# Two context attentions: a GpSimd addition in front of the softmax sums' product, and the heads' addition on VectorE

## The chip, the cores and the metric

The kernel runs on one core of one Trainium2 chip. The metric is the device time of one launch in microseconds (us), the median over runs. Engines are named as the profile names them: PE is TensorE's matmul, PEld its weight load, DVE is VectorE, ACT is ScalarE, POOL is GpSimd, SP is SyncE.

## The reference

The program is a four-layer network on `x` of 32 batches x 32 tokens x 128 features. Each layer adds a cross attention, an attention and a feed-forward part to `x`, all in float32. The change touches the cross attentions of layers 1 and 3, which look at a context of 257 tokens per batch with 16 heads of 8 features. Layer 3 is the plainer one:

```python
def _L3_xattn_ref(q, k, v, Wq, b_q, Wk, b_k, Wv, b_v, Wo, b_o):
    H, DH = 16, 8
    Q = (q @ Wq + b_q).reshape(B, Tq, H, DH)      # 32 x 32 queries
    K = (k @ Wk + b_k).reshape(B, Tk, H, DH)      # 32 x 257 keys
    V = (v @ Wv + b_v).reshape(B, Tk, H, DH)
    scores = jnp.einsum('bthd,bshd->bhts', Q, K) / jnp.sqrt(jnp.float32(DH))
    P = jax.nn.softmax(scores, axis=-1)
    out = jnp.einsum('bhts,bshd->bthd', P, V).reshape(B, Tq, D)
    return out @ Wo + b_o
```

Layer 1 has the same shape with a tanh on queries and keys, a temperature, and a mask over the keys.

## The kernel before, in words

Both attentions share one set of functions; a prefix `n` ("l1x" or "l3x") picks the semaphores. A batch `b` (0 to 31) is the unit of work. Its 257 keys are two chunks of 128 and one last key that is treated apart for all batches at once.

After the keys and values of all batches are projected, the engines run one loop over `i`, each in its own written-out order (`ctx_tensor`, `ctx_scalar`, `ctx_vector`, `ctx_gpsimd`). Within block `i` TensorE computes:

- `turned_tensor(i)`: the scores of batch i with keys on the partitions (L1075), the mask (L1080, layer 1 alone) and the subtracted maxima (L1083). ScalarE then takes the exponential of all 1024 columns into `PTX`, two buffers (`turned_scalar`, L1091);
- in every fourth block (i = 3, 7, ..., 27) `turn_tensor` (L1058), which turns the maxima of four batches. It waits for GpSimd's split of these maxima (`parts_gpsimd`, semaphore `_pt`) and for the maximum of batch i + 5 (`_mx`). VectorE copies the result (`turn_vector`, L1062);
- `values_tensor(i - 1)`: the probabilities times the values (L1105, read from `TURNS`) and the probabilities times ones (L1105, read from `CST`), which gives the softmax sums. Each is 4 groups of heads x 2 key chunks, 8 matmuls, which the profile counts as 16;
- `scores_tensor(i + 6)`: the scores of batch i + 6 with queries on the partitions (L1024 mask, L1027), for their maxima. It waits for the maximum of batch i + 5. VectorE takes the maxima (`scores_vector`, L1033).

The output of `values_tensor` holds each head's columns in blocks, of which only the matching ones count. After every second batch VectorE multiplies 128 x 512 PSUM values by a 0/1 pattern into `OUTS` (`values_vector`, L1114), and GpSimd adds the four heads' blocks in two steps (`values_gpsimd`, L1122 and L1124) into rows 3 (values) and 4 (sums) of `SCRATCH`. In VectorE's order `values_vector` stands behind `scores_vector(i + 5)` at even i, and the next thing behind it is `scores_vector(i + 6)`. GpSimd also spreads the queries of four batches at i = 5, 9, 13, 17 (`spread_gpsimd`, L1131), and at i = 30 and 31 multiplies the last key's probabilities with its values (`last_gpsimd`, L1174, semaphore `_tl`). At the end `finish_vector` runs four times, on a quarter of the tokens each: it adds the last key's part (L1181, L1183), takes the reciprocal (L1185) and multiplies (L1187). Its second addition waits for `_tl`.

The same pattern of a multiplication followed by two VectorE reductions over heads 32 columns apart already stands in the kernel's small attentions (`block_take`, L449 and L454).

Of the kernel before, what the change touches and what calls it, by code (L numbers as in the profile page):

```python
# [19 lines left out]
HB = 512  # L20
# [106 lines left out]
for _name, _block in constant_blocks().items():  # L127
# [55 lines left out]
    "ctx_c3": [("l1x_c3", 128), ("l2x_c3", 64), ("l3x_c3", 128)],  # L183
    **{"ctx_" + s: [("l1x_" + s, n), ("l3x_" + s, n)] for s, n in (
        ("k", B), ("kev", B), ("kv", B), ("vev", B), ("vl", 1), ("vlc", 1), ("q0", 2), ("qb", 8), ("a", B), ("mx", B),
        ("pt", 8), ("tu", 8), ("ng", 8), ("st", B), ("ex", B), ("od", B), ("fx", 16), ("yo", 16), ("pr", 1), ("nt", 1),
        ("ls", 2), ("el", 2), ("tl", 2), ("att", 4))},
}
FAMILY = {}
# [7 lines left out]
def build(nc, io):  # L197
    ctx = ExitStack()
    with ctx:
        def sb(name, shape, dt=F32):  # L200
            return ctx.enter_context(nc.sbuf_tensor(name, shape, dt))
# [15 lines left out]
        ps = ctx.enter_context(nc.psum_tensor("ps", [P, 8, HB], F32))
# [5 lines left out]
        SCRATCH = sb("SCRATCH", [P, 6, T])  # L223
# [55 lines left out]
        PX = sb("PX", [P, 2, 4, KEYS])  # L279
# [675 lines left out]
        CB = sb("CB", [P, RING, KEYS])  # L955
        VALL = part_of_turns(0, "p (b c) -> p b c", b=B, c=2 * P)
        PTX = sb("PTX", [P, 2, 2, HB])
# [1 line left out]
        RX = sb("RX", [P, 2, P])  # L959
        NEGMAX, NEGROW = RX[:, 0, :], RX[:, 1, :]  # L960
        OUTS = PX[:].rearrange("p r g k -> p (r g k)")[:, 0:2 * HB].rearrange("p (r c) -> p r c", r=2)
        SUMS = PX[:].rearrange("p r g k -> p (r g k)")[:, 2 * HB:3 * HB].rearrange("p (r c) -> p r c", r=2)
        QUADS = sb("QUADS", [P, 4, P], BF16)
        ROWS = sb("ROWS", [P, 8, P], BF16)
        MAXP = sb("MAXP", [P, 2, P], BF16)
# [2 lines left out]
        LEFTQ = sb("LEFTQ", [P, 16])  # L968
        MASKL = sb("MASKL", [Q, P], BF16)
        VLF = sb("VLF", [P, B])  # L970
        BO = sb("BO", [P, 1])

        def ctx_loads(sp, n):
# [33 lines left out]
        def last_vector(dve, n, bo):  # L1007
            dve.wait_ge(sem(n + "_vl"), since(n + "_vl", 1))
            dve.tensor_copy(VLF[:], ps[:, 4, 0:B])
            dve.tensor_tensor(BO[:], ps[:, 4, B:B + 1], vec(bo), ALU.add)  # L1010
            dve.drain().then_inc(sem(n + "_vlc"), 1)
# [81 lines left out]
        def values_tensor(pe, n, b):  # L1093
            m, s = b // 2, b % 2 * P
            bank = 6 + m % 2
            pe.wait_ge(sem(n + "_ex"), since(n + "_ex", b + 1))
            if b == 0:
                pe.wait_ge(sem(n + "_vev"), since(n + "_vev", B))
            if b % 2 == 0 and m >= 2:
                pe.wait_ge(sem(n + "_fx"), since(n + "_fx", m - 1))  # L1100
            for x in range(2):
                for c in range(2):
                    for g in range(4):
                        lhs = VALL[:, b, c * P + 32 * g:c * P + 32 * g + 32] if x == 0 else cst("ones")[:, 0:32]
                        i = pe.matmul(ps[32 * g:32 * g + 32, bank, 2 * x * P + s:2 * x * P + s + P], lhs,  # L1105
                                      PTX[:, b % 2, g // 2, c * 2 * P + g % 2 * P:c * 2 * P + g % 2 * P + P],
                                      start=(s == 0 and x == 0 and c == 0), stop=(c == 1), skip_group_check=True)
            i.then_inc(sem(n + "_od"), 1)

        def values_vector(dve, n, m):  # L1110
            dve.wait_ge(sem(n + "_od"), since(n + "_od", 2 * m + 2))
            if m >= 2:
                dve.wait_ge(sem(n + "_yo"), since(n + "_yo", m - 1))
            dve.tensor_tensor(OUTS[:, m % 2, :].rearrange("p (x c) -> p x c", x=4),  # L1114
                              ps[:, 6 + m % 2, :].rearrange("p (x c) -> p x c", x=4),
                              over(cst("in_four"), 1, 4), ALU.mult).then_inc(sem(n + "_fx"), 1)

        def values_gpsimd(pool, n, m):
            pool.wait_ge(sem(n + "_fx"), since(n + "_fx", m + 1))
            four = OUTS[:, m % 2, :].rearrange("p (x h c) -> p x h c", x=4, h=4)  # L1120
            two = SUMS[:, m % 2, :].rearrange("p (x h c) -> p x h c", x=4, h=2)
            pool.tensor_tensor(two, four[:, :, 0:2], four[:, :, 2:4], ALU.add)  # L1122
            pool.drain()
            pool.tensor_tensor(SCRATCH[:, 3:5, 2 * m * Q:(2 * m + 2) * Q].rearrange("p x (b q) -> p x b q", b=2),  # L1124
                               two[:, :, 0].rearrange("p (x b) q -> p x b q", x=2),
                               two[:, :, 1].rearrange("p (x b) q -> p x b q", x=2), ALU.add).then_inc(sem(n + "_yo"), 1)

        def spread_gpsimd(pool, n, t):
            if t >= 4:
# [42 lines left out]
        def last_gpsimd(pool, n, h):  # L1172
            pool.wait_ge(sem(n + "_el"), since(n + "_el", h + 1))
            pool.tensor_tensor(half(A1, h).rearrange("p (b q) -> p b q", q=Q), half(A5, h).rearrange("p (b q) -> p b q", q=Q),  # L1174
                               over(VLF[:, 16 * h:16 * h + 16], 2, Q), ALU.mult).then_inc(sem(n + "_tl"), 1)

        def finish_vector(dve, n, x):
            c = slice(2 * P * x, 2 * P * (x + 1))
            dve.wait_ge(sem(n + "_el"), since(n + "_el", x // 2 + 1))
            dve.wait_ge(sem(n + "_yo"), since(n + "_yo", 4 * x + 4))  # L1180
            dve.tensor_tensor(A4[:, c], A4[:, c], A5[:, c], ALU.add)  # L1181
            dve.wait_ge(sem(n + "_tl"), since(n + "_tl", x // 2 + 1))
            dve.tensor_tensor(A3[:, c], A3[:, c], A1[:, c], ALU.add)  # L1183
            dve.drain()
            dve.reciprocal(A4[:, c], A4[:, c])  # L1185
            dve.drain()
            dve.tensor_tensor(A2[:, c], A3[:, c], A4[:, c], ALU.mult).then_inc(sem(n + "_att"), 1)  # L1187
# [53 lines left out]
        def ctx_gpsimd(pool, n):  # L1241
            pool.wait_ge(sem(n + "_q0"), since(n + "_q0", 2))
            spread_gpsimd(pool, n, 0)
            spread_gpsimd(pool, n, 1)
            parts_gpsimd(pool, n, 0)
            spread_gpsimd(pool, n, 2)
            spread_gpsimd(pool, n, 3)
            product_gpsimd(pool, n)
            for i in range(B + 2):
                if i % 4 == 2 and i + 2 < B:  # L1250
                    parts_gpsimd(pool, n, (i + 2) // 4)
                if i >= 3 and i % 2 == 1:
                    values_gpsimd(pool, n, (i - 3) // 2)
                if i % 4 == 1 and 4 <= (i + 11) // 4 < NT and i >= 5:
                    spread_gpsimd(pool, n, (i + 11) // 4)
                if i in (30, 31):
                    last_gpsimd(pool, n, i - 30)
# [1089 lines left out]
```

## Time and profile before

| | |
|---|---|
| median of 3 runs | 1236.0 us (1231.91 to 1236.95) |
| profiled execution, its time | 1242.69 us |
| its span, first to last instruction | 1240.9 us |
| busy: PE, PEld | 944.3 us (76%), 580.7 us (47%) |
| busy: DVE, ACT, POOL | 638.9 us (51%), 328.5 us (26%), 200.0 us (16%) |
| loop of layer 1's attention | about 338.75 to 453 us of the span |
| loop of layer 3's attention | about 896 to 997 us of the span |

Busy time is the sum over one engine's instructions; a wait shows as the idle time in front of an instruction, with the instruction that ended it. The profiled execution took 6.7 us more than the median of the runs, so differences are worked out inside the profiled one and then set against the median.

### The profile page before, as it was taken

What the parts mean: (1) busy time and instruction counts of PE and PEld (TensorE: products, weight loads), DVE (VectorE), ACT (ScalarE), POOL (GpSimd) and SP (SyncE); (2) the same over time, 40 slices, a digit from 0 to 9 for tenths busy, and PEclk for the clock granted to TensorE, in tenths of its full rate; (3) what the DMA queues carried; (4) which work ended last, traced back from release to release, by engine and by line L of the source; (5) the groups of instructions that cost most, each with busy time, mean ns of one, the idle gap of its engine ahead of it and who ended that gap; (6) DMA issues with size and microseconds to landing.
All of it is one profiled execution on the core that took longest, in us unless ns stands there. A gap on an engine that the chain in (4) does not pass through costs nothing.

```text
span 1240.9 us, 20614 instructions
## 1 busy us (share of the span) xinstructions
PE 944.3 (76%) x8684; PEld 580.7 (47%) x8686; DVE 638.9 (51%) x968; ACT 328.5 (26%) x522; POOL 200.0 (16%) x247
## 2 busy tenths in 40 slices
PE   6172479999899976756789444879899965299998
PEld 3132344336655645634556234676666633144443
DVE  3956568224544456464443776213655456941333
ACT  3130016433332221022222211103333322135331
POOL 3003207440334210000000300000343303000000
PEclk8575559999999986566555656869999976569999
DMA  5040000002200003000122000241200030000000
GB/s 185 1 140 1 2 1 1 1 0 60 61 2 2 3 1 135 1 1 1 37 100 68 1 2 0 86 135 53 68 2 3 2 138 1 1 18 0 1 1 17
DMA packets 25016, 41.36 MB, mean 33 GB/s; under 512 B 5696, under 2 KB 16859, under 8 KB 24671
## 3 DMA queue, kind: packets, MB, share of 16 engines
q1 hardware_dynamic: 24927, 40.07, 9.9%
q8 instruction: 68, 1.11, 0.4%
q14 instruction: 21, 0.17, 0.0%
HBM read 39.54 MB, written 0.52 MB: 32 GB/s over the span
## 4 chain that ended last, share of the span: by engine, by line
PE 62%; DVE 19%; issue 6%; DVEq 6%; ACT 3%; DMA 2%; POOL 1%; POOLq 0%; ACTq 0%; SPq 0%
PE ps L2089 5%; PE ps L2113 5%; PE ps L1075 5%; PE ps L1105 5%; PE ps L382 3%; PE ps L824 3%; PE ps L796 3%; PE ps L802 3%; PE ps L1027 2%; PE ps L1586 2%; PE ps L303 2%; PE ps L336 2%; DVE SCRATCH L454 2%; PE ps L988 2%; PE ps L992 2%
## 5 line engine op out<-in xcount | busy, mean ns | idle before, releaser
L398 POOL TENSOR_TENSOR SHARED<-SCRATCH,CST 128x512 f32<-128x512 f32 x40 | 52.7, 1354 | 381.1 <-DVEq L1745 239.4
L1033 DVE TENSOR_REDUCE RX<-ps 128x4 f32<-128x1028 f32 x64 | 78.6, 1229 | 52.8 <-PE ps L1027 52.8
L1091 ACT ACTIVATE PTX<-ps 128x1024 f32<-128x1024 f32 x64 | 65.5, 1024 | 140.8 <-PE ps L1083 140.8
L430 PE MATMUL ps<-SHARED,TOK 32*32 32x128 f32 (+1 forms) x1280 | 30.0, 392 | 80.8 <-DVE SHARED L449 67.6
L2198 DVE TENSOR_TENSOR SHARED<-SHARED,ps 128x512 f32<-128x512 f32 x64 | 39.0, 683 | 84.6 <-PE ps L2104 84.6
L416 PE MATMUL ps<-SHARED,SCRATCH 32*32 32x128 f32 x1280 | 29.6, 400 | 63.0 <-DVE SCRATCH L684 19.5
L1075 PE MATMUL ps<-SHARED 64*128 64x256 f32 x512 | 72.6, 402 | 1.7 <-ACT PTX L1091 1.7
L348 ACT ACTIVATE SCRATCH<-SCRATCH 128x512 f32<-128x512 f32 x28 | 17.6, 630 | 208.2 <-DVE SCRATCH L358 208.2
L1131 POOL TENSOR_TENSOR SHARED<-SCRATCH,CST 128x1024 f32<-128x1024 f32 x16 | 31.8, 1996 | 223.9 <-DVE SCRATCH L2006 175.9
L2154 ACT ACTIVATE SHARED<-ps,BIAS 128x512 f32<-128x512 f32 x72 | 49.3, 687 | 67.3 <-PE ps L2089 67.3
L943 POOL TENSOR_TENSOR SHARED<-SCRATCH 128x512 f32<-128x512 f32 x36 | 49.8, 1406 | 92.7 <-ACT SCRATCH L864 92.7
L2089 PE MATMUL ps<-XN,TURNS 128*128 128x512 f32 x128 | 64.0, 629 | 0.0
L430 PEld LDWEIGHTS ps<-SHARED,TOK 32*32 32x32 f32 x1280 | 20.6, 136 | 88.9 <-issue 56.3
L2113 PE MATMUL ps<-SHARED,TURNS 128*128 128x512 f32 x128 | 60.1, 595 | 0.0
L1075 PEld LDWEIGHTS ps<-SHARED 64*128 64x128 f32 x512 | 44.7, 186 | 24.0 <-issue 21.3
L416 PEld LDWEIGHTS ps<-SHARED,SCRATCH 32*32 32x32 f32 x1280 | 19.3, 132 | 72.2 <-issue 57.5
L1114 DVE TENSOR_TENSOR PX<-ps,CST 128x512 f32<-128x512 f32 x32 | 22.1, 691 | 51.6 <-PE ps L1105 51.6
L303 PEld LDWEIGHTS ps<-CST,SCRATCH 128*128 128x128 f32 x256 | 38.2, 232 | 20.3 <-ACT SCRATCH L348 18.4
L931 DVE TENSOR_TENSOR SHARED<-SHARED,ps 128x512 f32<-128x512 f32 x32 | 20.6, 684 | 52.2 <-PE ps L815 52.2
L1027 PE MATMUL ps<-SHARED 32*128 32x257 f32 x512 | 42.4, 401 | 2.5 <-DVE RX L1033 1.6
L303 PE MATMUL ps<-CST,SCRATCH 128*128 128x1 f32 (+2 forms) x256 | 39.3, 283 | 6.5 <-ACT SCRATCH L348 6.0
L1001 DVE COPY TURNS<-ps 128x256 f32<-128x256 f32 x64 | 27.1, 423 | 30.8 <-PE ps L992 30.8
(444 smaller groups left out, 1910.4 us busy)
## 6 DMA issues: line engine op xcount, KB each, us to landing
CB<-in_ctx SPq DMA_DIRECT2D x64, 128.5 KB, 2.2
TURNS<-in_l2f_w SPq DMA_DIRECT2D x32, 256.0 KB, 3.7
TURNS<-in_ctx SPq DMA_DIRECT2D x8, 514.0 KB, 3.8
TURNS<-in_ctx_tok SPq DMA_DIRECT2D x8, 512.0 KB, 4.7
TURNS<-in_l3f_w SPq DMA_DIRECT2D x1, 3584.0 KB, 13.9
TURNS<-in_l0f_w SPq DMA_DIRECT2D x2, 1536.0 KB, 9.7
CST<-in_constants SPq DMA_DIRECT2D x1, 1805.5 KB
WTS<-in_weights SPq DMA_DIRECT2D x1, 1792.0 KB, 13.8
```

What stands on the lines that cost most here:

```text
L303: m = pe.matmul(ps[:, banks[0] + h, t * k:(t + 1) * k], half(sq, h)[:, t * P:(t + 1) * P], column, start=True, stop=True)
L398: pool.tensor_tensor(MASKED[:, 4 * t:4 * t + 4, :].rearrange("p b (h q) -> p b h q", h=4), over(tile4(src, t), 2, 4), over(cst("in_four"). ...
L430: m = pe.matmul(ps[32 * g:32 * g + 32, 4 + b, s * width:(s + 1) * width], values[32 * b:32 * b + 32, 2 * u + s, 32 * g:32 * g + 32], PT[32 ...
L943: pool.tensor_tensor(half(UNIT[:, e % UNITS], h), half(SILU[:, e % 2], h), half(UP[:, e % 2], h), ALU.mult).then_inc(sem("l0f_unit"), 1)
L1027: m = pe.matmul(ps[:, g, 0:KEYS], QB[32 * g:32 * g + 32, b % 16, s:s + P], KALL[32 * g:32 * g + 32, b, :], start=not masked, stop=True)
L1033: dve.tensor_reduce(NEGMAX[:, 4 * b:4 * b + 4], ps[:, 0:4, 0:KEYS], AX.X, ALU.max, negate=True).then_inc(sem(n + "_mx"), 1)
L1075: pe.matmul(ps[:, 4 + r, c * 2 * P:(c + 1) * 2 * P], KALL[64 * r:64 * r + 64, b, c * P:(c + 1) * P], QB[64 * r:64 * r + 64, b % 16, :], st ...
L1091: act.activation(PTX[:, b % 2], ps[:, 4:6, :], ACT.Exp).then_inc(sem(n + "_ex"), 1)
L1105: i = pe.matmul(ps[32 * g:32 * g + 32, bank, 2 * x * P + s:2 * x * P + s + P], lhs, PTX[:, b % 2, g // 2, c * 2 * P + g % 2 * P:c * 2 * P ...
L2089: pe.matmul(ps[:, 2 * (n % 2) + h, :], w3(n // 4)[:, n % 4 * P:(n % 4 + 1) * P], half(XN, h), start=True, stop=True).then_inc(sem("l3f_h"), 1)
L2113: pe.matmul(ps[:, 6 + h, :], w3(n // 4)[:, 512 + n % 4 * P:512 + (n % 4 + 1) * P], half(UNIT3[:, n % 8], h), start=(n == 0), stop=(n == N3 ...
L2154: act.activation(half(UNIT3[:, n % 8], h), ps[:, 2 * (n % 2) + h, :], ACT.Gelu, bias=BIAS3[:, n // 4, n % 4:n % 4 + 1]).then_inc(sem("l3f_ ...
```

## The change

For each batch GpSimd now adds the two key chunks of the probabilities, 128 x 512 elements with two inputs, from `PTX` into a new view `PAIRED` (over the context ring `CB`, two buffers). The product with ones reads `PAIRED`, so it has 4 matmuls in place of 8, and it waits for the new semaphore `_pc` between the product with the values and itself. GpSimd's two additions of the heads' blocks go; VectorE does that work with two reductions of 128 x 256 elements to 128 x 64 right behind the multiplication, and the semaphore `_yo` and its waits go.

```diff
@@ values_tensor
-            for x in range(2):
-                for c in range(2):
-                    for g in range(4):
-                        lhs = VALL[:, b, c * P + 32 * g:c * P + 32 * g + 32] if x == 0 else cst("ones")[:, 0:32]
-                        i = pe.matmul(ps[32 * g:32 * g + 32, bank, 2 * x * P + s:2 * x * P + s + P], lhs,
-                                      PTX[:, b % 2, g // 2, c * 2 * P + g % 2 * P:c * 2 * P + g % 2 * P + P],
-                                      start=(s == 0 and x == 0 and c == 0), stop=(c == 1), skip_group_check=True)
+            for c in range(2):
+                for g in range(4):
+                    pe.matmul(ps[32 * g:32 * g + 32, bank, s:s + P], VALL[:, b, c * P + 32 * g:c * P + 32 * g + 32],
+                              PTX[:, b % 2, g // 2, c * 2 * P + g % 2 * P:c * 2 * P + g % 2 * P + P],
+                              start=(s == 0 and c == 0), stop=(c == 1), skip_group_check=True)
+            pe.wait_ge(sem(n + "_pc"), since(n + "_pc", b + 1))
+            for g in range(4):
+                i = pe.matmul(ps[32 * g:32 * g + 32, bank, 2 * P + s:2 * P + s + P], cst("ones")[:, 0:32],
+                              PAIRED[:, b % 2, g * P:(g + 1) * P], start=False, stop=True, skip_group_check=True)
             i.then_inc(sem(n + "_od"), 1)
+
+        def pair_gpsimd(pool, n, b):
+            pool.wait_ge(sem(n + "_ex"), since(n + "_ex", b + 1))
+            if b >= 2:
+                pool.wait_ge(sem(n + "_od"), since(n + "_od", b - 1))
+            chunks = PTX[:, b % 2].rearrange("p r (c k) -> p c r k", c=2)
+            pool.tensor_tensor(PAIRED[:, b % 2, :].rearrange("p (r k) -> p r k", r=2), chunks[:, 0], chunks[:, 1],
+                               ALU.add).then_inc(sem(n + "_pc"), 1)
@@ values_vector, values_gpsimd
-            if m >= 2:
-                dve.wait_ge(sem(n + "_yo"), since(n + "_yo", m - 1))
...
-        def values_gpsimd(pool, n, m):
-            pool.wait_ge(sem(n + "_fx"), since(n + "_fx", m + 1))
-            four = OUTS[:, m % 2, :].rearrange("p (x h c) -> p x h c", x=4, h=4)
-            two = SUMS[:, m % 2, :].rearrange("p (x h c) -> p x h c", x=4, h=2)
-            pool.tensor_tensor(two, four[:, :, 0:2], four[:, :, 2:4], ALU.add)
...
+            dve.drain()
+            four = OUTS[:, m % 2, :].rearrange("p (x b h q) -> p x b q h", x=2, b=2, h=4)
+            for x in range(2):
+                dve.tensor_reduce(SCRATCH[:, 3 + x, 2 * m * Q:(2 * m + 2) * Q].rearrange("p (b q) -> p b q", b=2),
+                                      four[:, x], AX.X, ALU.add)
@@ finish_vector
-            dve.wait_ge(sem(n + "_yo"), since(n + "_yo", 4 * x + 4))
@@ ctx_gpsimd
-                if i >= 3 and i % 2 == 1:
-                    values_gpsimd(pool, n, (i - 3) // 2)
+                if i < B:
+                    pair_gpsimd(pool, n, i)
                 if i % 4 == 1 and 4 <= (i + 11) // 4 < NT and i >= 5:
                     spread_gpsimd(pool, n, (i + 11) // 4)
                 if i in (30, 31):
                     last_gpsimd(pool, n, i - 30)
```

VectorE's order at the start of layer 1's loop, before, from the first multiplication (L1114, at i = 2) to the second:

```order
L1114 TENSOR_TENSOR PX<-ps,CST 128x512
L1033 TENSOR_REDUCE RX<-ps 128x4
L1062 TENSOR_TENSOR MAXR<-ps,CST 128x256
L1033 TENSOR_REDUCE RX<-ps 128x4
L1114 TENSOR_TENSOR PX<-ps,CST 128x512
```

And now (L1122 is the multiplication, L1128 the two new reductions):

```order
L1122 TENSOR_TENSOR PX<-ps,CST 128x512
L1128 TENSOR_REDUCE SCRATCH<-PX 128x64 x2
L1033 TENSOR_REDUCE RX<-ps 128x4
L1062 TENSOR_TENSOR MAXR<-ps,CST 128x256
L1033 TENSOR_REDUCE RX<-ps 128x4
L1122 TENSOR_TENSOR PX<-ps,CST 128x512
```

The two reductions stand between the multiplication and what follows it. In the first 12 of the 16 places of an attention that is the maximum (L1033) of the following odd block.

GpSimd's order at the end of layer 3's loop, before (L1122 and L1124 add the heads' blocks, L1174 is the last key's product):

```order
L1174 TENSOR_TENSOR SCRATCH<-SCRATCH,VLF 128x512
L1122 TENSOR_TENSOR PX<-PX 128x256
L1124 TENSOR_TENSOR SCRATCH<-PX 128x2x64
L1174 TENSOR_TENSOR SCRATCH<-SCRATCH,VLF 128x512
L1122 TENSOR_TENSOR PX<-PX 128x256
L1124 TENSOR_TENSOR SCRATCH<-PX 128x2x64
```

And now (L1117 is the addition of the key chunks, L1177 the last key's product; the first row's five are batches 26 to 30):

```order
L1117 TENSOR_TENSOR CB<-PTX 128x512 x5
L1177 TENSOR_TENSOR SCRATCH<-SCRATCH,VLF 128x512
L1117 TENSOR_TENSOR CB<-PTX 128x512
L1177 TENSOR_TENSOR SCRATCH<-SCRATCH,VLF 128x512
L398 TENSOR_TENSOR SHARED<-SCRATCH,CST 128x512 x8
```

The last key's two products now stand behind the additions of batches 30 and 31.

## Rows read from the trace of the kernel before

**Rows 1.** Windows of the two loops: span, busy us of PE, PEld, DVE, ACT, POOL, clock.

```profile
338.75:446.00 107.25, 106.27 (x1773) 63.85 (x1769) 47.27 (x55) 32.40 (x33) 37.28 (x70) 1.00 0.01 2
...
894.00:991.00 97.00, 94.23 (x1559) 61.80 (x1559) 48.81 (x60) 34.49 (x35) 39.73 (x72) 1.00 0.01 2
```

**Rows 2.** Timeline, layer 1, i = 18 and the start of 19: start, us, engine, line.

```profile
399.83 0.73 PEld L1075 LDWEIGHTS ps<-SHARED 64*128 64x128 f32 x8 [0.33 <-issue]
...
401.27 0.25 POOL L1044 CAST MAXP<-RX 128x16 bf16<-128x16 f32 x1 [1.29 <-DVE RX L1033]
...
401.55 0.38 PEld L1105 LDWEIGHTS ps<-PTX,TURNS 128*32 128x32 f32 x16 [0.23 <-issue]
...
401.66 1.02 ACT L1091 ACTIVATE PTX<-ps 128x1024 f32<-128x1024 f32 x1 [2.35 <-PE ps L1083]
...
401.90 0.46 PEld L1105 LDWEIGHTS ps<-PTX,CST 128*32 128x32 f32 x16
...
402.56 0.10 PEld L1024 LDWEIGHTS ps<-MBIAS,SELQ 32*128 32x128 bf16 x4 [0.20 <-issue]
...
402.69 0.69 DVE L1114 TENSOR_TENSOR PX<-ps,CST 128x512 f32<-128x512 f32 x1 [1.49 <-PE ps L1105]
402.79 0.25 POOL L1052 CAST MAXP<-LEFTQ 128x16 bf16<-128x16 f32 x1
403.21 0.73 PEld L1075 LDWEIGHTS ps<-SHARED 64*128 64x128 f32 x8 [0.33 <-issue]
...
403.36 1.23 DVE L1033 TENSOR_REDUCE RX<-ps 128x4 f32<-128x1028 f32 x1
...
404.93 0.23 PE L1058 MATMUL ps<-IDB,MAXP 128*128 128x128 bf16 x1
```

**Rows 3.** Timeline, just before layer 1's loop: a product behind a semaphore wait.

```profile
336.55 0.61 PE L992 MATMUL ps<-WTS,CB 128*128 128x128 f32 x4
```

**Rows 4.** The page's costliest groups: busy, mean ns; idle before, releaser.

```profile
L1131 POOL TENSOR_TENSOR SHARED<-SCRATCH,CST 128x1024 f32<-128x1024 f32 x16 | 31.8, 1996 | 223.9 <-DVE SCRATCH L2006 175.9
...
L1075 PE MATMUL ps<-SHARED 64*128 64x256 f32 x512 | 72.6, 402 | 1.7 <-ACT PTX L1091 1.7
```

**Rows 5.** Timeline, layer 3, i = 2 and the start of 3.

```profile
901.59 0.73 PEld L1075 LDWEIGHTS ps<-SHARED 64*128 64x128 f32 x8 [0.33 <-issue]
...
903.88 0.31 PEld L1027 LDWEIGHTS ps<-SHARED 32*128 32x128 f32 x8 [0.20 <-issue]
...
904.02 0.69 DVE L1114 TENSOR_TENSOR PX<-ps,CST 128x512 f32<-128x512 f32 x1 [1.06 <-PE ps L1105]
...
904.52 0.73 PEld L1075 LDWEIGHTS ps<-SHARED 64*128 64x128 f32 x8 [0.33 <-issue]
...
906.04 0.22 PE L1058 MATMUL ps<-IDB,MAXP 128*128 128x128 bf16 x1 [0.16 <-DVE RX L1033]
```

**Rows 6.** DVE groups, shapes apart: the reductions over heads in the small attentions.

```profile
L454 DVE TENSOR_REDUCE SCRATCH<-SHARED 128x128 f32<-128x512 f32 x32 | 31.4, 1024 | 1.5
...
L454 DVE TENSOR_REDUCE SCRATCH<-SHARED 128x128 f32<-128x256 f32 x8 | 3.0, 418 | 0.4
```

**Rows 7.** One line's instructions, min/median/max ns: GpSimd with two dense inputs.

```profile
L943 POOL TENSOR_TENSOR SHARED<-SCRATCH x36: 1258/1274/3318, 187.6 to 274.5; 128x512 f32<-128x512 f32 x36
```

**Rows 8.** Timeline, the end of layer 1's attention.

```profile
441.48 1.05 POOL L1174 TENSOR_TENSOR SCRATCH<-SCRATCH,VLF 128x512 f32<-128x512 f32 x1 [3.36 <-ACT SCRATCH L1170]
...
444.79 1.02 ACT L1091 ACTIVATE PTX<-ps 128x1024 f32<-128x1024 f32 x1 [3.39 <-PE ps L1083]
...
445.83 0.69 DVE L1114 TENSOR_TENSOR PX<-ps,CST 128x512 f32<-128x512 f32 x1 [9.11 <-PE ps L1105]
...
446.60 0.84 POOL L1122 TENSOR_TENSOR PX<-PX 128x256 f32<-128x256 f32 x1 [4.07 <-DVE PX L1114]
446.77 0.95 DVE L1183 TENSOR_TENSOR SCRATCH<-SCRATCH 128x256 f32<-128x256 f32 x1
...
450.30 0.42 DVE L1183 TENSOR_TENSOR SCRATCH<-SCRATCH 128x256 f32<-128x256 f32 x1
```

More of the change, by code:

```diff
@@ L185 @@
         ("k", B), ("kev", B), ("kv", B), ("vev", B), ("vl", 1), ("vlc", 1), ("q0", 2), ("qb", 8), ("a", B), ("mx", B),
-        ("pt", 8), ("tu", 8), ("ng", 8), ("st", B), ("ex", B), ("od", B), ("fx", 16), ("yo", 16), ("pr", 1), ("nt", 1),
+        ("pt", 8), ("tu", 8), ("ng", 8), ("st", B), ("ex", B), ("od", B), ("fx", 16), ("pc", B), ("pr", 1), ("nt", 1),
         ("ls", 2), ("el", 2), ("tl", 2), ("att", 4))},
@@ L961, in build @@
         OUTS = PX[:].rearrange("p r g k -> p (r g k)")[:, 0:2 * HB].rearrange("p (r c) -> p r c", r=2)
-        SUMS = PX[:].rearrange("p r g k -> p (r g k)")[:, 2 * HB:3 * HB].rearrange("p (r c) -> p r c", r=2)
         QUADS = sb("QUADS", [P, 4, P], BF16)
@@ L970, in build @@
         VLF = sb("VLF", [P, B])
+        PAIRED = CB[:].rearrange("p r k -> p (r k)")[:, 0:2 * HB].rearrange("p (r c) -> p r c", r=2)
         BO = sb("BO", [P, 1])
@@ L1116, in values_vector @@
                               over(cst("in_four"), 1, 4), ALU.mult).then_inc(sem(n + "_fx"), 1)
-        def values_gpsimd(pool, n, m):
-            pool.wait_ge(sem(n + "_fx"), since(n + "_fx", m + 1))
-            four = OUTS[:, m % 2, :].rearrange("p (x h c) -> p x h c", x=4, h=4)
-            two = SUMS[:, m % 2, :].rearrange("p (x h c) -> p x h c", x=4, h=2)
-            pool.tensor_tensor(two, four[:, :, 0:2], four[:, :, 2:4], ALU.add)
[L1123 to L1126, printed above, removed]
+            dve.drain()
[3 more added lines that the diff above has]
+                                      four[:, x], AX.X, ALU.add)
         def spread_gpsimd(pool, n, t):
```

## The prediction

> **What bounds the kernel now.** I read the windows of the two loops first. TensorE is busy 106.27 of 107.25 us in layer 1 and 94.23 of 97.00 us in layer 3, at the full granted clock; no other engine is busy for much over half of the stretch [rows 1]. So a shorter TensorE block shortens the loop, as long as no other engine's work becomes late. The timeline then shows who has slack. A block of layer 1 lasts 403.21 - 399.83 = 3.38 us [rows 2], one of layer 3 lasts 904.52 - 901.59 = 2.93 us [rows 5]. In layer 3 the turn of the maxima (L1058) already waits 0.16 us for VectorE's maximum [rows 5]. That small wait is what made me follow VectorE's order rather than count busy shares. At the end of each attention TensorE has nothing to do, and VectorE's chain of multiplications, additions and reciprocals sets the time.
>
> **What TensorE saves.** The product with ones loads 16 times in 0.46 us, and half of it goes: 0.23 us a batch [rows 2]. The whole stretch to the next product is 402.56 - 401.90 = 0.66 us, of which I take the rest as a tail that stays. Halving all of it would give 0.33. The saving counts only in blocks that TensorE paces. Blocks 26, 27, 30 and 31 have no scores behind them and wait for the exponential (the 1.7 us of L1075, in six blocks [rows 4]); blocks 1 to 25, 28 and 29 count. That is 27 x 0.23 = 6.2 us an attention, 12.4 us for both.
>
> **The new wait on GpSimd.** A satisfied wait costs TensorE nothing that I can see: L992 waits for a semaphore between two products and shows no idle time [rows 3]. GpSimd's addition has two dense inputs like L943, whose median is 1.27 us and minimum 1.26 us [rows 7]. The other end is L1131 with twice the elements, 2.00 us [rows 4]. The exponential ends at 401.66 + 1.02 = 402.68 and the addition would end near 404.03. TensorE wants it where the product with ones starts in the next block, 3.38 us behind 401.90, less the 0.23 saved: 405.05 [rows 2]. In ordinary blocks that hides it with 1.0 us to spare (about 0.8 in layer 3, whose blocks are shorter). After the split of the maxima (401.27 to 403.04) it is still in time. Where the spread of queries (2.00 us) comes too (i = 5, 9, 13, 17), GpSimd does addition, spread, split, addition. In time from the start of block i, in layer 1: 2.93 + 1.27 + 2.00 + 1.78, with about 0.16 before the second addition and 1.27 for it, is 9.41, less two blocks (3.2 and 3.15) is 3.06, and TensorE can go on at about 3.15. TensorE will by then want it at 3.02 because of the next paragraph. That is 0.1 to 0.2 late, four times: 0.7 us in layer 1, 0.2 in layer 3.
>
> **What VectorE gets.** The reductions add heads 32 columns apart, as L454 does: 1.02 us for 512 elements, 0.42 for 256 with two heads only [rows 6]. For 256 elements with four heads I take half of the first plus a little fixed cost, 0.54 us; the low end is 0.42, the high end 0.58. A start follows the last about 0.06 us before the first one's end, and the drain costs 0.08, so the multiplication is followed by I = 0.08 + 2 x 0.49 = 1.06 us of new work before the next maximum (0.80 at the low end).
> The cost comes out in odd blocks. Layer 1: the multiplication starts at 402.69 - 399.83 = 2.86, with the shorter block 2.63. The maximum starts 0.67 after it now [rows 2], then 0.67 + I, and lasts 1.23; TensorE sees it 0.08 later. In the next block, which starts at 3.15, that is 2.63 + 0.67 + I + 1.23 + 0.08 - 3.15 = 1.46 + I = 2.52. The turn wants it at 404.93 - 403.21 = 1.72, so it waits 0.81; the scores want it at 2.50, so an odd block without a turn waits nothing. Layer 3: the turn waits already, at 906.04 - 904.52 = 1.52 into the block, so all of I is added: 1.06. The scores want it at 903.88 - 901.59 - 0.23 = 2.06 and get it at 2.58: 0.52 [rows 5].
> An attention has six turns behind a multiplication (i = 3 to 23) and six other such odd blocks. Waits: 6 x 0.81 = 4.9 in layer 1; 6 x 1.06 + 6 x 0.52 = 9.5 in layer 3; with GpSimd's lateness 15.3 us. The loops together thus lose 15.3 - 12.4 = 2.9 us.
>
> **The end of each attention.** Here VectorE is the chain. Two multiplications with reductions stand in it (i = 30 and 32): 2 x 1.06 = 2.1 us. The last key's product for the first half ran at 441.48 and was long done; now it stands behind the addition of batch 30, whose exponential ends at 444.79 + 1.02 = 445.81. It ends at 445.89 + 1.27 + 0.05 + 1.05 = 448.26. VectorE's second addition, at 446.77 before, would come at 447.83 and waits 0.5 us. Before, this addition took 0.95 beside GpSimd's L1122, against 0.42 alone, and that happened twice: 1.06 us that go with L1122 [rows 8]. The second last-key product, behind the addition of batch 31, should run into VectorE's last multiplication of the quarter, some 0.5 us. Sum: 2.1 + 0.5 - 1.06 + 0.5 = 2.05, 4.1 us for both.
> So a step of two inputs on GpSimd holds up a step of two inputs on VectorE: 0.95 against 0.42 us [rows 8]. The Trainium skill says the same (SBUF — State Buffer, "SBUF: two separate sides"): the port pair that the two engines share is an exclusive lock, and a VectorE operation with two SBUF inputs, or in a two-port mode, waits for the whole GpSimd one. By that rule the loop's multiplication (one input in PSUM) and the reductions (one input) stay free; if they did not, the time would be rival 3's.
> The Trainium skill also prices the reductions (Vector Engine (DVE) Microarchitecture Reference, "5.2 Measured stream behaviour on trn2"): 1.75 to 2.5 ns per column when elements are not adjacent, plus about 75 ns, which as an estimate is 0.52 to 0.72 us each. The trace's 1.02 us for 512 is 2.0 ns an element with its fixed part [rows 6], so it speaks for the lower half; at 0.72 the sum would be some 9 us higher.
>
> **Sum.** 2.9 + 4.1 = +7.0 us on the profiled execution's 1242.7. That one stands 6.7 us above the median of the runs, so I set the difference on the median: 1236.0 + 7.0 = 1243.
>
> **Rivals.**
> 1. Cheap reductions, near no change. VectorE's maximum takes 1.23 us for 1028 elements [rows 2], 1.2 ns each; at that rate a reduction takes 0.31, I = 0.58. The waits fall to 6 x 0.33 + 6 x 0.58 + 6 x 0.04 = 5.7, but GpSimd is then the late one at the eight spread places (0.65 and 0.54 each, 4.8 us), and the ends cost 2. Together 5.7 + 4.8 + 2.0 - 12.4 = 0: 1236. For it: the row with two heads, 0.42. Against it: the row with four heads, the same pattern. Chance 0.22.
> 2. Faster: the saving is larger than the loading shows. With half of the 0.66 us stretch, 0.33 a batch, the sum is 7.0 - 54 x 0.10 = +1.6: 1238. It ends below 1230 only if removing eight of 16 passes frees 0.47 us a batch, above half of what the whole stretch takes. Chance 0.10, nearly all of it above that point.
> 3. GpSimd is late in many blocks, because its addition shares something with the busy loop. L943 has one instance of 3.32 us [rows 7]. At 2.0 us an addition the ordinary blocks still hide it, but the eight spread places are 1.4 us later and the ends 1.5 together: +13, 1256 with the 7.0. Chance 0.13.
> 4. The forecast, with its own bounds: 0.42 for a reduction gives +3 (waits 9.7, GpSimd 3.0, gain 12.4, ends 2.9), 0.58 and 1.41 us for the addition give +11. Chance 0.55.
>
> **Range and chances.** The measurement tells about 0.5% from no change, 6.2 us. The forecast is close to it: of its 0.55 I put 0.36 above +6.2 and 0.19 below; rival 3 is slower, rival 1 is the same, rival 2 is mostly the same or a little faster. Faster 0.08, same 0.43, slower 0.49. The range goes from just below rival 1 to the upper bound of the forecast with a little of rival 3: 1234 to 1250.
>
> **What would show it.** In the profile after: the product with ones as 8 in place of 16, 0.23 us shorter; GpSimd's addition near 1.27 us; VectorE's L1128 near 0.54 us (0.42 makes me too pessimistic); L1058 waiting 0.8 us in layer 1 and 1.2 in layer 3 for VectorE's maximum, six times each; the first scores product of layer 3's blocks 5, 9, ... waiting 0.5 us; no wait of TensorE for GpSimd except behind the spread; the last stretch of each attention about 2 us longer. The prediction is wrong if the turn finds its maximum in time, if TensorE waits for GpSimd in ordinary blocks, or if the clock falls during the new waits, for which no row here gives a price inside a loop.

## The result, and the profile after

The changed kernel takes 1242.74 us (1241.35 to 1248.04, 5 runs) against 1236.0 us (the kernel before has 5 runs here, with the same median): ratio 1.0069, 95% interval 1.0042 to 1.0096, so 5 to 12 us slower. The forecast was 1243. The profiled execution took 1242.74 us with a span of 1241.0.

The total came out as forecast, but its parts did not. I measure each attention from its first L1075 to the first VectorE instruction behind its last quarter (L1304, formerly L1302, in layer 1; L388 on `BO` in layer 3). I call this its stage:

| us | layer 1 | layer 3 | between them | behind |
|---|---|---|---|---|
| before | 121.3 | 108.1 | 436.0 | 236.7 |
| after | 124.1 | 118.6 | 425.3 | 234.6 |
| sum of the forecast's terms | +1.5 | +5.5 | 0 | 0 |
| measured | +2.8 | +10.5 | (see the first experiment) | |

The two attentions are 13.2 us longer, not 7.0. Layer 1, blocks 18 and 19, in the timeline of the changed kernel:

```profile
400.24 0.73 PEld L1075 LDWEIGHTS ps<-SHARED 64*128 64x128 f32 x8 [0.33 <-issue]
...
402.30 0.24 PEld L1108 LDWEIGHTS ps<-CB,CST 128*32 128x32 f32 x8
...
402.88 0.69 DVE L1122 TENSOR_TENSOR PX<-ps,CST 128x512 f32<-128x512 f32 x1 [1.28 <-PE ps L1108]
...
403.40 0.73 PEld L1075 LDWEIGHTS ps<-SHARED 64*128 64x128 f32 x8 [0.33 <-issue]
...
403.67 1.10 DVE L1128 TENSOR_REDUCE SCRATCH<-PX 128x64 f32<-128x256 f32 x2
...
404.68 1.22 DVE L1033 TENSOR_REDUCE RX<-ps 128x4 f32<-128x1028 f32 x1
...
404.99 2.60 POOL L1117 TENSOR_TENSOR CB<-PTX 128x512 f32<-128x512 f32 x2 [0.22 <-issue]
...
406.05 0.22 PE L1058 MATMUL ps<-IDB,MAXP 128*128 128x128 bf16 x1 [0.87 <-DVE RX L1033]
...
406.55 0.24 PEld L1108 LDWEIGHTS ps<-CB,CST 128*32 128x32 f32 x8
```

The block is 403.40 - 400.24 = 3.16 us long (3.38 in [rows 2]) and the product with ones loads in 0.24 us (0.46). The maximum L1033 starts 404.68 - 402.88 = 1.80 us behind the multiplication's start, where it was 0.67: the new work in front of it (the forecast's I) is 1.13 us. The turn L1058 then waits 0.87 us. GpSimd's two additions end at 407.59 at the latest, the first of them near 406.3, before the product at 406.55 that reads it.

The prices of one reduction and one addition (min/median/max ns of a line's instructions):

```profile
L1128 DVE TENSOR_REDUCE SCRATCH<-PX x64: 571/594/617, 348.0 to 999.9; 128x64 f32<-128x256 f32 x64
```

```profile
L1117 POOL TENSOR_TENSOR CB<-PTX x64: 1259/1268/1464, 341.8 to 993.0; 128x512 f32<-128x512 f32 x64
```

TensorE's waits in layer 1's attention (us in total, times, longest):

```profile
PE ps L1058 <- DVE RX L1033: 5.2, 6, 0.9
...
PE ps L1108 <- POOL CB L1117: 0.7, 1, 0.7
```

and in layer 3's:

```profile
PE ps L1058 <- DVE RX L1033: 7.9, 6, 1.3
...
PE ps L1027 <- DVE RX L1033: 3.3, 7, 0.5
PE ps L1161 <- DVE NEGP L1156: 1.8, 1, 1.8
...
PE ps L1108 <- POOL CB L1117: 1.2, 2, 0.9
```

The turn's wait is there six times in each, as forecast. No step of the forecast names the wait on L1156. The waits for GpSimd (L1117) do not stand behind the spread, where the forecast had them. The 0.7 and 0.9 us are batch 31's product behind the loop; its result is not used before the last multiplication of i = 32, 4 us later. The other 0.26 us stand in layer 3's block 1: GpSimd is still at L1142, the product of the last key and the queries, in front of its first addition, and the block is 3.19 us long where the later ones are 2.72. The wait on L1156 stands in layer 3's block 28:

```profile
979.30 1.26 POOL L1117 TENSOR_TENSOR CB<-PTX 128x512 f32<-128x512 f32 x1 [1.24 <-ACT PTX L1091]
979.31 1.33 DVE L1156 CAST NEGP<-RX 128x128 bf16<-128x128 f32 x1
...
980.79 1.78 PE L1161 MATMUL ps<-SCRATCH,CST 128*128 128x512 f32 x2 [1.84 <-DVE NEGP L1156]
...
982.36 1.49 PE L1167 MATMUL ps<-NEGP,ROWS 128*128 128x64 bf16 x24
```

L1146 to L1156 are VectorE's row chain: it turns the rows' maxima and splits them for the last scores. The copy L1156 takes 0.23 us alone and 1.33 beside GpSimd's addition. TensorE waits 1.84 us for it, then runs L1161 in 1.78 us and L1167 in 1.49, where the same products took 1.12 and 0.86 before. The granted clock of that stretch is 0.70 in the windows, and 1.00 in the loop ahead of it:

```profile
887.80:979.30 91.50, 78.75 (x1181) 48.62 (x1177) 60.65 (x78) 29.67 (x29) 54.91 (x69) 1.00 0.01 2
979.30:985.00 5.70, 4.21 (x34) 2.82 (x36) 3.01 (x4) 0.00 (x0) 1.26 (x1) 0.70 0.01 1
```

From 981.10 to 984.40 it is 0.50, the lower level (1.2 GHz), in place of the upper one (2.4 GHz). The wait alone does not decide that. The run with GpSimd's order changed, below, has the same wait of 1.84 us at the same place, at a granted clock of 1.00, and its products keep their length. These are its rows:

```profile
984.45 1.33 DVE L1156 CAST NEGP<-RX 128x128 bf16<-128x128 f32 x1
...
985.92 1.10 PE L1161 MATMUL ps<-SCRATCH,CST 128*128 128x512 f32 x2 [1.84 <-DVE NEGP L1156]
```

So 1.6 us of layer 3's 118.6 belong to the lower clock of this one execution, and what brought it on stays open. The end of layer 1's attention, which answers to [rows 8]:

```profile
446.00 0.69 DVE L1122 TENSOR_TENSOR PX<-ps,CST 128x512 f32<-128x512 f32 x1 [7.48 <-PE ps L1108]
...
446.78 1.10 DVE L1128 TENSOR_REDUCE SCRATCH<-PX 128x64 f32<-128x256 f32 x2
...
447.51 1.05 POOL L1177 TENSOR_TENSOR SCRATCH<-SCRATCH,VLF 128x512 f32<-128x512 f32 x1
...
447.80 1.04 DVE L1183 TENSOR_TENSOR SCRATCH<-SCRATCH 128x256 f32<-128x256 f32 x1
...
448.77 0.41 DVE L1185 TENSOR_TENSOR SCRATCH<-SCRATCH 128x256 f32<-128x256 f32 x1
...
450.50 1.04 POOL L1177 TENSOR_TENSOR SCRATCH<-SCRATCH,VLF 128x512 f32<-128x512 f32 x1
...
451.08 0.74 DVE L1189 TENSOR_TENSOR SCRATCH<-SCRATCH 128x256 f32<-128x256 f32 x1
...
462.50 0.74 DVE L1304 TENSOR_SCALAR SCRATCH<-ps,BO 128x512 f32<-128x512 f32 x1
```

From the multiplication of i = 30 to the end it is 462.50 - 446.00 = 16.5 us, 14.25 before. Both of GpSimd's late last-key products (L1177) meet an operation of VectorE with two SBUF inputs: the first addition L1183, 1.04 us in place of 0.41, and the multiplication L1189, 0.74 in place of 0.43 (0.51 in layer 3).

### The profile page after: what moved, and what is told of

Read it like the earlier page. It is cut to its first block, busy times and chain, and to the rows that moved or that the text cites. A ratio compares the mean times of both kernels' runs of the same rounds, so it can differ in the third digit from the quotient of the medians.

```text
span 1241.0 us, 19678 instructions
## 1 busy us (share of the span) xinstructions
PE 920.7 (74%) x8172; PEld 556.6 (45%) x8174; DVE 674.5 (54%) x1032; ACT 328.6 (26%) x522; POOL 241.4 (19%) x247
## 4 chain that ended last, share of the span: by engine, by line
PE 58%; DVE 23%; issue 7%; DVEq 6%; ACT 3%; DMA 2%; POOL 2%; SPq 0%; ACTq 0%; POOLq 0%
PE ps L2091 5%; PE ps L2115 5%; PE ps L1075 4%; PE ps L382 3%; PE ps L824 3%; PE ps L796 3%; PE ps L802 3%; PE ps L1588 2%; PE ps L1103 2%; DVE RX L1033 2%; PE ps L303 2%; DVE SCRATCH L1128 2%; DVE SCRATCH L454 2%; PE ps L988 2%; PE ps L992 2%
## 5 line engine op out<-in xcount | busy, mean ns | idle before, releaser
L1033 DVE TENSOR_REDUCE RX<-ps 128x4 f32<-128x1028 f32 x64 | 78.4, 1224 | 38.5 <-PE ps L1027 38.5
L1117 POOL TENSOR_TENSOR CB<-PTX 128x512 f32<-128x512 f32 x64 | 81.2, 1272 | 84.4 <-ACT PTX L1091 80.5
L1075 PE MATMUL ps<-SHARED 64*128 64x256 f32 x512 | 72.9, 403 | 2.8 <-ACT PTX L1091 2.8
L1075 PEld LDWEIGHTS ps<-SHARED 64*128 64x128 f32 x512 | 44.8, 187 | 25.1 <-issue 21.8
L1122 DVE TENSOR_TENSOR PX<-ps,CST 128x512 f32<-128x512 f32 x32 | 22.1, 690 | 43.0 <-PE ps L1108 43.0
```

Source lines behind the costliest of these rows:

```text
L1033: dve.tensor_reduce(NEGMAX[:, 4 * b:4 * b + 4], ps[:, 0:4, 0:KEYS], AX.X, ALU.max, negate=True).then_inc(sem(n + "_mx"), 1)
L1075: pe.matmul(ps[:, 4 + r, c * 2 * P:(c + 1) * 2 * P], KALL[64 * r:64 * r + 64, b, c * P:(c + 1) * P], QB[64 * r:64 * r + 64, b % 16, :], st ...
L1117: pool.tensor_tensor(PAIRED[:, b % 2, :].rearrange("p (r k) -> p r k", r=2), chunks[:, 0], chunks[:, 1], ALU.add).then_inc(sem(n + "_pc"), 1)
```

## The experiments

Theory A is the forecast's mechanism: the saving on TensorE is real; VectorE's reductions in front of an odd block's maximum, GpSimd's order and the longer ends give it back. To it I added, after the result, that GpSimd's additions hold up VectorE's row chain. The rivals are that the saving is not there, and that the additions on GpSimd cost by themselves and not by their place.

**The kernel before, once more.**

> The kernel before, profiled once more. In the two profiled executions the attentions with their ends (first L1075 to the first residual step) lasted 121.3 and 108.2 us before, 124.1 and 118.6 us after, 13.2 us more, while the whole times were equal and the medians 6.7 us apart. Theory A: the stages repeat within 0.3 us and the first profiled execution was slow in layer 2, so that this one shows 121.3 and 108.2 again and a total near 1236. Rival: the stages themselves vary by microseconds, and then no stage difference of that size can be read from single traces.

Ratio 1.0005 (0.9981 to 1.0028). The stages were 121.3 and 108.2 us again, but the stretch between the attentions, which no change touches, took 433.5 us. Over all traces of this case it took from 425.3 to 436.0, with no order that follows the kernels. It is mostly shorter where the granted clock is higher: the mean is 0.66 in the longest (before) and 0.68 in the shortest (changed kernel). Why that clock differs stays open. The stages can be compared to a few tenths, save for the 1.6 us at the lower clock. The total of one execution can't, and even a ratio of many runs is uncertain by 0.3%: the 13.2 us of the stages, 11.6 without the lower clock, stand beside an interval of 5 to 12 us for the total.

**The removed passes alone.** The product with ones over one chunk:

```diff
-                for c in range(2):
+                for c in range(2 - x):
...
-                                      start=(s == 0 and x == 0 and c == 0), stop=(c == 1), skip_group_check=True)
+                                      start=(s == 0 and x == 0 and c == 0), stop=(c == 1 - x), skip_group_check=True)
```

> The kernel before with the product with ones over the first key chunk alone: 4 matmuls in place of 8, no addition on GpSimd, no new wait. It leaves the second chunk out of the softmax sums. Theory A: 0.23 us in 54 blocks, 12.4 us less (ratio 0.990), blocks of 3.15 and 2.71 us. Rival of the larger saving: 0.33 us, 17.8 us less (0.986). Rival of no saving (the passes were hidden behind the tail of the array): under 3 us less.

Ratio 0.9891 (0.9859 to 0.9922), and stages of 115.2 and 102.0 us: 6.1 less in each. The timeline of weight loads shows the product with ones and what follows it:

```profile
397.77 0.24 PEld L1105 LDWEIGHTS ps<-PTX,CST 128*32 128x32 f32 x8
398.20 0.10 PEld L1024 LDWEIGHTS ps<-MBIAS,SELQ 32*128 32x128 bf16 x4 [0.20 <-issue]
```

From one to the other it is 0.43 us, 0.66 before. The forecast's 0.23 in 27 blocks is 6.2 an attention. Both rivals on the saving's size fall.

**The heads' addition alone.** TensorE and the rest of GpSimd as before:

```diff
-                if i >= 3 and i % 2 == 1:
-                    values_gpsimd(pool, n, (i - 3) // 2)
+            # in values_vector, behind the multiplication: the drain and two reductions of the change
```

> The kernel before with only the heads' addition moved to VectorE; TensorE keeps all 16 passes and GpSimd gets nothing new. Theory A, with the measured 0.59 us a reduction (I = 1.13 us): the turn waits 0.87 us in layer 1 and 1.3 in layer 3, the scores of layer 3's other odd blocks 0.36; the loops lose 14 us and the ends about 2.4: 16 us more (ratio 1.013), and VectorE's small chain of L1150 and L1156 keeps its 0.29 and 0.23 us. Rival, that GpSimd's additions and not VectorE's order cost the time: under 4 us more.

Ratio 1.0132 (1.0094 to 1.0171), stages 128.2 and 118.6: 17.3 us more in both. TensorE's waits in layer 1, then in layer 3:

```profile
PE ps L1058 <- DVE RX L1033: 5.2, 6, 0.9
```

```profile
PE ps L1058 <- DVE RX L1033: 7.9, 6, 1.3
PE ps L1027 <- DVE RX L1033: 2.3, 8, 0.4
```

The turn's waits are the changed kernel's own, with nothing new on GpSimd. The scores wait less, 0.35 us and not 0.53, in blocks that are 0.22 longer. The row chain kept 0.29 and 0.23 us. The loops lost 14.7 us and each end 1.3.

**The key chunks' addition alone,** with the heads' addition left on GpSimd, ahead of it in the order:

```diff
+                if i >= 3 and i % 2 == 1:
+                    values_gpsimd(pool, n, (i - 3) // 2)
                 if i < B:
                     pair_gpsimd(pool, n, i)
```

> The changed kernel with the heads' addition left on GpSimd: additions of key chunks and of heads both there, TensorE with half of the product with ones. Theory A: 12.4 us gained; the turn finds its maximum; but GpSimd is now late behind the spread in eight blocks, 0.95 us in layer 1 and 1.6 in layer 3 (10 us together, hidden in the changed kernel under VectorE's lateness), the ends cost 2 us, and L1150 and L1156 run beside GpSimd's additions, so layer 3's last scores wait about 2 us: 0 to +4 us against before. Rival, that VectorE's order is all that costs: 10 us less than before.

Ratio 1.0029 (1.0006 to 1.0051), stages 120.9 and 112.6: 4 us more, with 12.2 saved on TensorE. Layer 3's waits (a line number is one higher here, L1109 is the product with ones, L1169 the last scores):

```profile
PE ps L1109 <- POOL CB L1118: 5.1, 7, 1.8
PE ps L1059 <- POOL MAXP L1053: 2.9, 4, 0.9
PE ps L1169 <- DVE NEGP L1164: 1.4, 1, 1.4
```

and VectorE's groups in the row chain:

```profile
L1156 DVE CAST NEGP<-RX 128x128 bf16<-128x128 f32 x2 | 1.5, 764 | 0.1
...
L1158 DVE TENSOR_TENSOR RX<-RX,NEGP 128x128 f32<-128x128 f32 x2 | 0.9, 438 | 0.1
```

The turn finds VectorE's maximum in time, and GpSimd is the late one: the product waits for its addition, the turn for its split of the maxima. That lateness did not show in the changed kernel, because TensorE was already waiting for VectorE. The row chain is stretched here as well, and was not in the run before this one, so the additions on GpSimd are what stretches it.

**The row chain earlier.**

```diff
+                if i == 26:
+                    dve.drain()
+                    rows_vector(dve, n)
                 if i % 4 == 3 and i + 1 < B:
                     turn_vector(dve, n, (i + 1) // 4)
-                if i == 27:
-                    dve.drain()
-                    rows_vector(dve, n)
```

> The changed kernel with one step of VectorE's order moved: the small chain that splits the maxima's rows (transpose, L1150 to L1156) runs at i = 26, right behind the last maximum, and not at i = 27. In the changed kernel two of its steps took 1.2 and 1.3 us in place of 0.29 and 0.23 in layer 3, beside GpSimd's additions, and TensorE then waited 1.84 us and ran three products at the lower clock. Theory A (the two engines hold each other up, and the chain is on the path there): layer 3's stage falls from 118.6 to about 115.2 us, layer 1's stays at 124.1 within 0.4. Rival (the wait is only the loop's lateness arriving there): both stages stay within 0.5.

Stages 124.1 and 116.1 us: 2.5 less in layer 3, of 3.4 expected. Its groups and a new wait of layer 3:

```profile
L1150 DVE TENSOR_TENSOR RX<-RX,NEGP 128x128 f32<-128x128 f32 x2 | 0.6, 320 | 0.1
...
L1156 DVE CAST NEGP<-RX 128x128 bf16<-128x128 f32 x2 | 0.5, 227 | 0.1
```

```profile
PE ps L1075 <- DVE MAXR L1062: 0.8, 1, 0.8
```

The chain is nearly back at its own length (0.32 and 0.23 us), the 1.84 us and the lower clock are gone, but the copy of the turned maxima, now behind chain and reductions, is 0.8 us late. The total's ratio was 1.011 (1.0081 to 1.0138), which by itself tells nothing of 2.5 us against the changed kernel's 1.0069.

**The reductions in the odd block,** behind its maximum and turn:

```diff
+                if i >= 3 and i % 2 == 1 and i < B:
+                    heads_vector(dve, n, (i - 3) // 2)      # drain and the two reductions
                 if i >= 2 and i % 2 == 0:
                     values_vector(dve, n, i // 2 - 1)       # the multiplication alone
+                if i == B:
+                    heads_vector(dve, n, i // 2 - 1)
```

> The changed kernel with the two reductions taken out from behind the multiplication and put into the odd block, behind its maximum and its turn. Theory A: the turn and the scores find their maxima in time, 6 us less in layer 1 and 10 less in layer 3; GpSimd then shows as late behind the spread (0.7 to 1.6 us in eight blocks), as in the run with the additions alone. Stages near 121 and 114.5 us against 124.1 and 118.6. Rival (the reductions cost by their length wherever they stand): both stages within 1 us of the changed kernel's.

Ratio 1.0040 (1.0013 to 1.0067), stages 122.1 and 112.4: 2.0 and 6.2 less than the changed kernel's. Layer 1's wait, and layer 3's:

```profile
PE ps L1108 <- POOL CB L1117: 3.3, 5, 0.9
```

```profile
PE ps L1108 <- POOL CB L1117: 4.2, 6, 1.0
PE ps L1058 <- POOL MAXP L1052: 2.8, 4, 0.7
```

The waits for VectorE's maximum shrink from 7.9 to 0.3 us in layer 3, and GpSimd's come in their place. The gain is larger in the loops (3.2 and 7.4 us), since each end grew by 1.2: 17.7 and 17.5 us. The wait in layer 3's row chain is 0.6 us here and the clock stays up, which is part of the 6.2. The same reductions in another place cost less, so it was the place.

**GpSimd's order.**

```diff
+                if i in (30, 31):
+                    last_gpsimd(pool, n, i - 30)
                 if i < B:
                     pair_gpsimd(pool, n, i)
-                if i % 4 == 1 and 4 <= (i + 11) // 4 < NT and i >= 5:
-                    spread_gpsimd(pool, n, (i + 11) // 4)
-                if i in (30, 31):
-                    last_gpsimd(pool, n, i - 30)
+                if i % 4 == 0 and 4 <= (i + 12) // 4 < NT and i >= 4:
+                    spread_gpsimd(pool, n, (i + 12) // 4)
```

> The changed kernel with GpSimd's order mended: the spread of queries at i = 4, 8, 12, 16 in place of 5, 9, 13, 17, and the last key's two products ahead of the additions of batches 30 and 31. Theory A: the spread's place is worth nothing as long as VectorE is later than GpSimd, and the last products give back about 0.9 us at each end: stages near 123.2 and 117.7. Rival (GpSimd's order already costs in the loop): 3 to 5 us less in each stage.

Ratio 1.0079 (1.0053 to 1.0106), stages 123.8 and 116.9. Layer 1 gains 0.3 of the 0.9 expected. Layer 3 gains 1.7, and 1.6 of it are in blocks 28 and 29 (5.71 and 3.83 us long, 6.97 and 4.16 in the changed kernel): they are the lower clock, which this execution doesn't show, and not the order. The rival's 3 to 5 us are not there: GpSimd's order is worth almost nothing as long as VectorE is later.

**All three orders.**

> The changed kernel with all three orders mended (reductions in the odd block, row chain at i = 26, spread and last products of GpSimd earlier). Theory A: what is left is the saving of 12.4 us and about 1.4 us more at each end from the reductions in VectorE's chain: stages near 116.5 and 103.4 us (121.3 and 108.2 before), 9.5 us less than the kernel before (ratio 0.992). The parts add up to more than their single effects, since GpSimd's lateness hides behind VectorE's. Rival (the additions on GpSimd and VectorE's longer work cost by themselves): no faster than the kernel before.

Ratio 0.9928 (0.9903 to 0.9954), stages 118.2 and 105.7. By the ratio it is 6 to 12 us faster than the kernel before. Its stages are 5.6 us shorter than those of the kernel before and 18.8 shorter than the changed kernel's. Layer 1's loop up to the multiplication of i = 30, in the windows:

```profile
339.48:440.44 100.96, 99.67 (x1531) 57.25 (x1527) 62.42 (x82) 32.05 (x32) 58.69 (x72) 1.00 0.01 2
```

It was 445.83 - 338.76 = 107.07 us before: the whole saving of 6.1 is kept. The three edits alone gave 2.5, 8.2 and 2.0 us against the changed kernel's stages, together 12.7, with the 1.6 us of the lower clock counted three times; all at once they give 18.8. The end did not come out as expected, and the stages are about 2 us above the 116.5 and 103.4 that were. It is 17.2 us long, and its timeline shows why:

```profile
440.72 1.27 POOL L1117 TENSOR_TENSOR CB<-PTX 128x512 f32<-128x512 f32 x1 [2.41 <-ACT PTX L1091]
...
441.05 1.23 DVE L1185 TENSOR_TENSOR SCRATCH<-SCRATCH 128x256 f32<-128x256 f32 x1
441.95 1.23 POOL L1179 TENSOR_TENSOR SCRATCH<-SCRATCH,VLF 128x512 f32<-128x512 f32 x1
442.19 1.26 DVE L1187 TENSOR_TENSOR SCRATCH<-SCRATCH 128x256 f32<-128x256 f32 x1
```

VectorE's two additions (L1185 and L1187 here), 0.42 us each when alone, stretch over GpSimd's addition and its last-key product (L1179).

**The end's quarters earlier,** first in the kernel before, then in the one with all three orders (there with a drain ahead of the last quarter):

```diff
+                if i == 30:
+                    finish_vector(dve, n, 0)               # ahead of values_vector
...
-                if i in (30, 31):
-                    finish_vector(dve, n, i - 30)
-            finish_vector(dve, n, 2)
+                if i == 31:
+                    finish_vector(dve, n, 1)
+                    finish_vector(dve, n, 2)
             finish_vector(dve, n, 3)
```

> The kernel before with three quarters of the end's work on VectorE moved ahead of the last two multiplications (first quarter before the multiplication of i = 30, second and third before that of i = 32). Theory A: at each end VectorE is the chain and stands idle for about 8 us before it, so that one quarter, about 3 us, goes into the idle time: stages near 118.5 and 105.5 us against 121.3 and 108.2 (ratio 0.996). Rival (TensorE's own last blocks set the end): no change.

Ratio 0.9975 (0.9956 to 0.9993), stages 119.4 and 106.8: 1.9 and 1.4 less, where 2.8 and 2.7 were expected.

> The kernel with all three orders mended and the same earlier quarters at the end. In the kernel with the three orders the ends took 17.2 us against 14.3 before, with VectorE's additions of 0.42 us stretched to 1.2 beside GpSimd's addition of batch 30. Theory A: 2.5 to 3.5 us less in each stage, near 115 and 102.7 us, ratio to the kernel before near 0.988. Rival (GpSimd's additions hold up the moved quarter as long as it gains): within 1 us of 118.2 and 105.7.

Ratio 0.9933 (0.9911 to 0.9955), stages 116.3 and 104.1, 1.9 and 1.7 less than without it: more than the rival allowed and less than theory A. The totals of the two versions can't be told apart. The moved quarter meets the next addition on GpSimd:

```profile
438.13 1.26 POOL L1117 TENSOR_TENSOR CB<-PTX 128x512 f32<-128x512 f32 x1 [2.23 <-ACT PTX L1091]
438.27 1.41 DVE L1191 TENSOR_TENSOR SCRATCH<-SCRATCH 128x256 f32<-128x256 f32 x1
```

**Both additions on GpSimd, in the new order.** The edit is that of the run with the addition alone, with the row chain at i = 26 and, in `ctx_gpsimd`, the order last key, key chunks, spread (at i = 4, 8, 12, 16), heads.

> The key chunks' addition and the heads' addition both on GpSimd, as in the run with the additions alone, but with GpSimd's order and the row chain's place mended. It asks whether the heads' addition had to move at all. Theory A: VectorE's chain stays short, GpSimd has 11.4 us of work in four blocks of 12.8 us (layer 1) and 11.2 us (layer 3), so layer 1 keeps the whole saving and layer 3 loses some 2 us of it: stages near 115.5 and 104.5 us, ratio 0.992 or below. Rival (GpSimd is full and late everywhere): stages near 120.9 and 112.6 as in the run without the orders.

Ratio 0.9983 (0.9961 to 1.0005), stages 117.3 and 110.6. Layer 1 is as good as with the heads on VectorE, layer 3 is not:

```profile
PE ps L1109 <- POOL CB L1118: 5.0, 8, 0.7
PE ps L1059 <- POOL MAXP L1053: 2.4, 5, 0.6
```

In the four blocks around each turn GpSimd is busy for 10.5 us. They would last 11.3 us in layer 3 if TensorE set the pace, and took 12.5. In this order the heads' addition makes GpSimd late in layer 3; another order was not tried. I expected 115.5 and 104.5 and was 2 and 6 us off.

## Why the prediction was right in the total and wrong in two parts

The lengths of TensorE's blocks, from one L1075 to the next in us, show where each term went. "Removed passes" is the run with the product with ones over one chunk.

| block | before | removed passes | changed |
|---|---|---|---|
| layer 1, even | 3.38 | 3.16 | 3.16 |
| layer 1, odd without a turn (6) | 3.38 | 3.16 | 3.32 |
| layer 1, with a turn (6) | 3.54 | 3.32 | 4.24 to 4.36 |
| layer 3, even | 2.94 | 2.72 | 2.72 |
| layer 3, odd without a turn (6) | 2.94 | 2.72 | 3.31 |
| layer 3, with a turn (6) | 3.31 | 3.10 | 4.24 to 4.37 |
| layer 3, block 1 | 2.94 | 2.72 | 3.19 |
| layer 3, block 28 | 4.05 | 3.83 | 6.97 |

**TensorE's saving** (0.23 us in 27 blocks, 12.4 us): right, 12.2 measured by itself.

**The wait on GpSimd:** right that ordinary blocks hide it; the addition took the 1.27 us of [rows 7]. The 0.9 us of lateness behind the spread did not show in the changed kernel, as VectorE made the turn later still. The waits in the run without VectorE's share show that the lateness is real once the cover goes. The forecast did not see layer 3's block 1, where GpSimd is still at other work: 0.5 us.

**VectorE's insertion:** right in mechanism, small in size. A reduction takes 0.594 us and not 0.54, I is 1.13 and not 1.06. Half of L454's time was too low, and the high end of 0.58 too. The Trainium skill's range in Vector Engine (DVE) Microarchitecture Reference, "5.2 Measured stream behaviour on trn2", 0.52 to 0.72 us as an estimate, held, although its rows are of programs with two inputs and a reduction has one. The turn waited 0.87 us (forecast 0.81) in layer 1 and 1.32 (1.22) in layer 3, the scores 0.5 (0.52). The blocks grew by a little more than these waits: 5.7 and 7.0 us with the turns (forecast 4.9 and 6.4), 1.0 and 3.6 in the other odd blocks (0 and 3.1).

**The end:** right within 0.3 us, in part by other operations than forecast. Forecast 2.05 us more at each, measured 16.50 - 14.25 = 2.25 in layer 1 and 16.27 - 14.25 = 2.0 in layer 3. The two multiplications with reductions cost 1.19 us each and not 1.06, and two stretched additions are gone. In their place it is the first addition that is held, for 0.63 us, where the forecast had the second one wait 0.5 for the last key's product; the multiplication is held for 0.3 (0.1 in layer 3), forecast 0.5.

**What failed** is that the sum has no term for VectorE's row chain. The forecast applies the rule on the shared port pair to the loop's multiplication and reductions alone. These did stay free, at 0.69 and 0.59 us, but the row chain that runs once between them has both kinds of operation that don't. It cost 1.84 us of waiting in layer 3, and in this execution about 1.6 us of products at the lower clock (1.78 - 1.12, 1.49 - 0.86 and 0.33 on the next L1075). The rule of the Trainium skill (SBUF — State Buffer, "SBUF: two separate sides") names an operation with two SBUF inputs, and the trace agrees: L1150 went from 0.29 to 1.20 us. It also names one in a two-port mode. The copy L1156 has one input and went from 0.23 to 1.33; no run here shows in which mode it ran. Reductions and reciprocals kept their time.

The forecast's last sentence named three signs of being wrong. The third came: the clock fell during a new wait. The second came outside ordinary blocks, the first not at all.

In layer 3 the terms are: saving -6.1; the turn blocks 7.0; the other odd blocks 3.6; the row chain 3.5 with the lower clock; block 1 0.5; the end 2.0. That is +10.5, as measured. In layer 1: -6.1 + 5.7 + 1.0 + 2.25 = +2.8, as measured. The 0.16 us by which six odd blocks of layer 1 grew I had put at nothing. That the median agreed with +7.0 while the stages say 13.2 (11.6 without the lower clock) is thus not a success of the sum: its interval of 5 to 12 us holds both 7.0 and 11.6, and the agreement is in part luck.

## What to carry to other kernels

When work is added to an engine with time to spare, look for the next instruction in its own queue and who waits for that one; the same two reductions cost 6 to 8 us less a few places later. Two late engines hide each other: change one order and measure, and the gain looks small until the second is changed as well. Compare a stage with a second execution before its clock is given a cause. Before an elementwise step goes to GpSimd, list every operation of VectorE that can fall beside it, the rare ones too, since one copy of 0.23 us was on TensorE's path.

## What the runs showed of the hardware that I had not expected

A copy from float32 to bfloat16 with one input (128 x 128) is held by a GpSimd addition as an operation with two inputs is: 1.33 us against 0.23. The hold shows as a longer operation and not as idle time in front of it. In these rows the operation that starts first goes through: L1156 started 0.01 us behind GpSimd's addition and was held. L1148, a copy like it, started at 976.71, 0.04 us ahead of an addition, and kept its 0.23 us, while that addition took 1.32 in place of 1.27. Waits of 0.87 and 1.33 us inside the loop left the granted clock at 1.00. A wait of 1.84 us was followed by TensorE products at the lower clock in one execution and not in another. A product behind a satisfied semaphore wait, with the same tile shape as the one ahead of it, started without idle time in all ordinary blocks.
